# Router logits folded into the first gate chunk, and the chunks of the feed-forward part laid out one to a position

## The chip, the cores and the metric

The kernel runs on one core of one Trainium2 chip. The metric is the device time of one execution in microseconds (us); lower is better. A core has TensorE (PE; its weight loads are listed as PEld), VectorE (DVE), ScalarE (ACT), GpSimd (POOL), and SyncE (SP), which here does nothing but issue DMAs in order.

## The reference

One transformer block on x of 32x64 = 2048 tokens, width 256, all in float32. First comes cross attention: queries from layernorm(x), keys and values from ctx_2048, 16 heads of width 16, every token against all 2048 keys, with queries, keys, values and the softmax weights rounded to 8 bit steps. Its output is projected and added to x with the factor tanh(g_xattn). Then comes a mixture of experts on xn = layernorm of that:

```
shared = (silu(xn @ sh_gate.T) * (xn @ sh_up.T)) @ sh_down.T        # 704 features
logits = xn @ router.T                                              # 8 experts, the best 2 are taken
combine = softmax over the two best, 0 elsewhere
out = sum_e combine[e] * ((silu(gate_e) * up_e) @ down_e.T)         # 176 features per expert
out = out + sigmoid(xn @ shared_gate.T) * shared
x = x + tanh(g_ffn) * out
```

All eight experts are computed for every token, so there are 8*176+704 = 2112 features, which the kernel treats as one wide layer whose gate values are multiplied by a share per token and expert.

## The kernel before, in words

The 2048 tokens are 16 tiles of 128 rows. After a first part (78 us) that makes keys, values and the first queries, the kernel walks through 256 units U = 16*t + s: tile t, head (position) s. `attend(t)` on each engine writes out, by hand, what that engine does at each position s; the engines run these lists in order and meet at semaphores.

A unit goes through all engines. PE makes its scores in two halves of 1024 keys (`scores`, L1014), two positions ahead. DVE keeps each half in the buffer `kept` and finds its maximum (`keep_half`, L801). POOL makes the bias of the exponential (`make_bias`, L525). ACT makes the exponential as 16 bit integers (`exp_row`, L651) into one of three buffers. SP issues two DMA transposes (`turn_ints`, L377), one for each half, into one of six slots; before each it waits for the unit's exponential and for the product that frees the slot (three units earlier). PE multiplies them with the values three positions later (`times_v`, L1054, lag 3). Scores are in the PSUM tensor X (two halves); the other four PSUM banks are FG, FU, FT and OB.

Into these positions the rest of two older tiles is woven. For tile t-1: `normalise_att` (DVE, s=3), `turn_att`, `project_att` (PE, L1072), `residual` and `moments` (DVE, s=6), `normalise_x1` (POOL), `turn_xn2` (PE, L1080), `copy_xn2` (ACT), then `route` (PE, L1087: four matmul records of nine columns), `read_logits` and `top_values` (DVE, L875 to L883), `route` on ACT (L665, L666) and `make_shares` on POOL (L500 to L509). Then come the 2112 features in six chunks of 352, spread over tiles t-1 and t-2: `make_gate` (PE, L1100, into FG), `read_gate` (ACT, L671 and L672), `gate_chunk` (POOL, L517 and L520), `make_up` (PE, L1108, into FU), `h_chunk` (DVE, L891). For tile t-2: five groups of transposes `turn_h` (PE, L1128), `copy_h` (ACT, L679), 17 blocks `down` (PE, L1141, two matmul records for each) and `final` (DVE, L857). Each of FG, FU, `th`, `gate` and `ga` is single, so chunk c+1 of a stage waits for the next stage of chunk c.

The PE positions of the chunks are given by `chunk_slot`: gate at s = 10, 12, 14, 0, 2, 4, up one position later. The positions 6 to 9 hold `turn_h`, most of `down`, `turn_xn2` and `route`. At s=11 POOL makes the shares before it makes the bias of the next unit. After unit 255 three more rounds of the lists (t = 16 to 18) finish tiles 14 and 15; only the last three units' `times_v` is left of the attention in them.

SP's list holds, beside 32 transposes for each tile, `swap_q` (two DMAs, L361), one store of a finished tile (L388) and one load of a residual tile (L383).

Of the kernel before, what the change touches and what calls it, by code (L numbers as in the profile page):

```python
# [21 lines left out]
P = 128  # L22
# [35 lines left out]
def build(nc, x, ctx_in, g_xattn, g_ffn, w_q, b_q, w_kv, b_kv, b_v_cols, w_p, b_p, w_route, w_gate, w_up, w_down, out):  # L58
    stack = ExitStack()
    with stack:  # L60
# [23 lines left out]
        gu_w = sb("gu_w", [P, CH, 2, FEATS], F32)  # L84
# [10 lines left out]
        w_r = sb("w_r", [P, CH, EXPERTS + 1], F32)  # L95
# [4 lines left out]
        half_tgf = sb("half_tgf", [P, 1], F32)  # L100
        id_f = sb("id_f", [P, P], F32)
# [88 lines left out]
        sig = carve(1)  # L190
# [71 lines left out]
        s_lo = sem("logits_made")  # L262
# [16 lines left out]
        N_WL = 5  # L279
        N_GW = 8  # L280
# [8 lines left out]
        def chunk_slot(t, s):  # L289

            if s < 0:
                t, s = t - 1, s + HEADS
            if s % 2 == 1 or 4 < s < 10:
                return -1, 0
            return (t - 1, (s - 10) // 2) if s >= 10 else (t - 2, 3 + s // 2)
# [112 lines left out]
        def _(pool):  # L408
# [60 lines left out]
            def prepare_weights():  # L469
# [4 lines left out]
                chain.inc(pool.tensor_scalar(half_tgf[:, :], tgates[:, 1:2], 0.5, None, ALU.mult))  # L474
                chain.step(pool.tensor_scalar(o_scale[:, :], v_step[:, :], tgates[:, 0:1], INT_UNIT, ALU.mult,
# [20 lines left out]
            def make_shares(n):  # L496
# [3 lines left out]
                chain.inc(pool.tensor_scalar(sig, th_sh, 0.5, 0.5, ALU.mult, ALU.add))  # L500
# [3 lines left out]
                chain.step(pool.tensor_scalar(share, share, half_tgf[:, :], None, ALU.mult))  # L504
                for k in range(2):
                    chain.inc(pool.tensor_scalar(pick[:, EXPERTS * k:EXPERTS * (k + 1)], lanes[:, :],  # L506
                                                 top_f[:, k:k + 1], share[:, k:k + 1], ALU.is_equal, ALU.mult))
                chain.step(pool.tensor_scalar(comb[:, EXPERTS:EXPERTS + 1], sig, half_tgf[:, :], None, ALU.mult))  # L508
# [28 lines left out]
            for t in range(TILES + 3):  # L537
                for s in range(HEADS):
                    n, c = chunk_slot(t, s - 1)
# [4 lines left out]
                    if s == 11 and real(t - 1):  # L544
                        make_shares(t - 1)
# [11 lines left out]
        def _(act):  # L557
# [8 lines left out]
            def load_gate_up(i):  # L566
# [3 lines left out]
                act.dma_start(gu_w[:, m, side, part], (w_up if side else w_gate)[m, :, part]).then_inc(s_gw, 16)  # L570
# [44 lines left out]
            for n in range(TILES + K_LAG):  # L615
# [6 lines left out]
                if n == 2:  # L622
# [4 lines left out]
                    load(w_r[:, :, :], w_route.rearrange("(m p) n -> p m n", p=P), s_wl)  # L627
# [40 lines left out]
            def read_gate(n, c):  # L668
                wait(act, s_ga, CHUNKS * n + c)
                act.wait_ge(s_gm, CHUNKS * n + c + 1)  # L670
                act.activation(th[:, :], FG[:, 0:CHUNK], ACT.Tanh, scale=0.5)  # L671
                act.activation(gate[:, :], FG[:, 0:CHUNK], ACT.Copy).then_inc(s_gr, 1)  # L672

            def copy_h(n, g):
# [5 lines left out]
                               [FT, FT, FG, FU, FG][g][0:rows, 0:P * (b - a)].rearrange(  # L680
                                   "p (b n) -> p b n", b=b - a), ACT.Copy).then_inc(s_hc, 1)

            def attend(t):
                for s in range(HEADS):
                    n, c = chunk_slot(t, s - 1)
# [10 lines left out]
                    if s == 10 and real(t - 1):  # L696
                        route(t - 1)
                    if real(n):
                        read_gate(n, c)
                    if s == 0 and real(t - 2):  # L700
                        copy_h(t - 2, 0)
                    if s == 2 and real(t - 2):
# [5 lines left out]
                    if s == 8 and real(t - 2):  # L708
                        copy_h(t - 2, 3)
                    if s == 9 and real(t - 2):  # L710
# [15 lines left out]
        def _(dve):  # L726
# [167 lines left out]
            def attend(t):  # L894
                for s in range(HEADS):
                    U = HEADS * t + s + 1
                    n, c = chunk_slot(t, s - 2)
# [20 lines left out]
                    if s == 9 and real(t - 1):  # L918
# [14 lines left out]
        def _(pe):  # L933
# [149 lines left out]
            def route(n):  # L1083

                pe.wait_ge(s_x2c, n + 1)
                for m in range(CH):
                    last = pe.matmul(FT[:, 0:EXPERTS + 1], xn2_t[:, bass.ts(m, P)], w_r[:, m, :], start=(m == 0),  # L1087
                                     stop=(m == CH - 1))
                last.then_inc(s_lo, 1)

            def make_gate(n, c):

                wait(pe, s_gr, CHUNKS * n + c)
                if c == 0:
                    wait(pe, s_hc, len(GROUPS) * n)
                pe.wait_ge(s_x2c, n + 1)
                if n == 0 and c == 0:
                    pe.wait_ge(s_gw, 16 * N_GW)
                for m in range(CH):
                    last = pe.matmul(FG[:, 0:CHUNK], xn2_t[:, bass.ts(m, P)],  # L1100
                                     gu_w[:, m, 0, CHUNK * c:CHUNK * (c + 1)], start=(m == 0), stop=(m == CH - 1))
                last.then_inc(s_gm, 1)

            def make_up(n, c):

                wait(pe, s_h, CHUNKS * n + c)
                for m in range(CH):
                    last = pe.matmul(FU[:, 0:CHUNK], xn2_t[:, bass.ts(m, P)],  # L1108
                                     gu_w[:, m, 1, CHUNK * c:CHUNK * (c + 1)], start=(m == 0), stop=(m == CH - 1))
                last.then_inc(s_um, 1)  # L1110

            def turn_h(n, g):

                a, b = GROUPS[g]
                bank = [FT, FT, FG, FU, FG][g]
                done = -(-min(P * b, FEATS) // CHUNK)
                pe.wait_ge(s_h, CHUNKS * n + done)
                if g == 0:
                    pe.wait_ge(s_lc, n + 1)
                if g == 1:  # L1120
                    pe.wait_ge(s_hc, len(GROUPS) * n + 1)
                if g == 2:
                    pe.wait_ge(s_gr, CHUNKS * (n + 1))
                if g == 4:
                    pe.wait_ge(s_hc, len(GROUPS) * n + 3)
# [19 lines left out]
            def attend(t):  # L1145
                for s in range(HEADS):
                    U = HEADS * t + s
                    n, c = chunk_slot(t, s)
                    m, d = chunk_slot(t, s - 1)
# [10 lines left out]
                    if 1 <= U - 1 < TILES:  # L1160
                        project_q(U - 1)
                    if s == 5 and front:
                        project_att(t - 1)
                    if s == 6 and back:
# [101 lines left out]
```

## Time and profile before

| what | value |
|---|---|
| median of 3 runs | 941.07 us (939.65 to 943.84) |
| the profiled execution's own time | 938.94 us |
| its span, first to last instruction | 937.1 us |
| busy in the span: PE, DVE, ACT, POOL | 854.3, 785.9, 727.3, 398.0 us |
| mean granted TensorE clock | 0.965 of full |
| DMA transposes | 512 (q1 in all: 94.2% of the span of 16 DMA engines) |
| first exponential of tile 0, 1, 2, 3 | 78.4, 139.1, 190.0, 241.1 us |
| first exponential of tile 15, last of all | 836.7, 883.5 us |

From tile 3 to tile 14 the first exponentials of neighbouring tiles are 49.2 to 50.4 us apart, 49.6 us on average. Engines overlap, so their busy times don't add up; a busy time near the length of a stage means only that the engine may be what bounds it. Of a matmul the end is modelled, and a busy PE holds some waiting.

### The profile page before, as it was taken

The page shows a single profiled execution, that of the slowest core. Times are in us where ns is not written, and L with a number is a line of the kernel's source. Part 1 is how long each engine was busy: PE and PEld are TensorE (multiplying, and loading weights), DVE is VectorE, ACT ScalarE, POOL GpSimd, SP SyncE. Part 2 cuts the span into 40 slices and gives each one's busy share as a digit, 9 for nine tenths or more (in the row PEclk, how much of TensorE's full clock was granted, in tenths as well). Part 3 has the DMA queues.
Part 4 walks back from the last instruction along what each step waited for, and adds up shares of the span by engine and source line. Part 5 has one row for each costly group of instructions (what it writes and reads, how often), then busy time and mean ns, then how long its engine had stood idle before and what let it go on. Part 6 is the DMA issues. An engine that isn't in the chain of part 4 may idle for free. (4 is left out here: it accounts for less than half of the span.)

```text
span 937.1 us, 21120 instructions
## 1 busy us (share of the span) xinstructions
PE 854.3 (91%) x7504; PEld 501.8 (54%) x7504; DVE 785.9 (84%) x1467; ACT 727.3 (78%) x964; POOL 398.0 (42%) x831
## 2 busy tenths in 40 slices
PE   6866777899999999999999999999999999999998
PEld 5743553445555555555555555555555555555565
DVE  4978999888989898898989898988898989889621
ACT  3665898787879787888888887888887979888722
POOL 3974552333444342534343343333443435243452
PEclk9986997799999999999999999999999999999999
DMA  6695999999999999999999999999999999999900
GB/s 189 181 226 106 183 198 167 170 179 164 180 181 180 184 178 189 176 182 184 182 175 183 184 184 182 172 187 181 187 178 173 191 184 176 177 173 181 183 9 12
DMA packets 580762, 160.43 MB, mean 171 GB/s; under 512 B 559664, under 2 KB 579632, under 8 KB 580656
## 3 DMA queue, kind: packets, MB, share of 16 engines
q1 hardware_dynamic: 576000, 151.85, 94.2%
q10 hardware_dynamic: 4656, 7.22, 2.6%
q8 instruction: 60, 0.98, 0.4%
q14 instruction: 46, 0.38, 0.2%
HBM read 14.30 MB, written 2.10 MB: 17 GB/s over the span
## 5 line engine op out<-in xcount | busy, mean ns | idle before, releaser
L651 ACT ACTIVATE ints<-kept,bias,s_all 128x2048 uint16<-128x2048 f32 x171 | 357.8, 2093 | 85.4 <-DMA turns<-ints 42.1
L801 DVE CUSTOM_DVE_ANT_0 kept<-X,zero,mx 128x1024 f32<-128x1024 f32 x256 | 327.6, 1280 | 42.2 <-DVE mx L801 30.0
L801 DVE CUSTOM_DVE_ANT_0 kept<-X,zero 128x1024 f32<-128x1024 f32 x256 | 311.5, 1217 | 24.7 <-ACT ints L651 15.0
L525 POOL TENSOR_SCALAR bias<-mx,nsq_all 128x1 f32<-128x1 f32 x256 | 69.3, 271 | 419.2 <-DVE mx L801 410.0
L1014 PE MATMUL X<-k_cols,q_cols 64*128 64x512 bf16 x512 | 203.3, 398 | 26.6 <-DVE mx L801 18.3
L1014 PE MATMUL X<-k_cols,q_swap 64*128 64x512 bf16 x512 | 203.3, 398 | 21.8 <-DVE mx L801 20.1
L651 ACT ACTIVATE early<-kept,bias,s_all 128x2048 uint16<-128x2048 f32 x85 | 177.9, 2093 | 38.8 <-POOL bias L525 25.0
L1141 PE MATMUL OB<-d_w,h_both 128*128 128x256 f32 (+1 forms) x544 | 153.5, 400 | 0.0
L1108 PE MATMUL FU<-gu_w,xn_t 128*128 128x352 f32 x384 | 137.2, 480 | 2.2 <-DVE h_both L891 2.1
L1054 PEld LDWEIGHTS OB<-v_rows,turns 128*128 128x128 f16 x2736 | 91.6, 96 | 87.3 <-issue 86.7
L1100 PE MATMUL FG<-gu_w,xn_t 128*128 128x352 f32 x384 | 138.0, 482 | 0.0
L1054 PE MATMUL OB<-v_rows,turns 128*128 128x16 bf16 x2736 | 122.6, 171 | 4.9 <-DVE xr L857 4.6
L1014 PEld LDWEIGHTS X<-k_cols,q_cols 64*128 64x128 bf16 x512 | 47.4, 93 | 117.6 <-issue 67.4
L1014 PEld LDWEIGHTS X<-k_cols,q_swap 64*128 64x128 bf16 x512 | 47.4, 93 | 95.4 <-DVE mx L801 62.4
L1141 PEld LDWEIGHTS OB<-d_w,h_both 128*128 128x128 f32 (+1 forms) x544 | 92.1, 191 | 8.6 <-issue 0.8
L520 POOL TENSOR_TENSOR gates_sb<-gates_sb 128x352 f32<-128x352 f32 x96 | 89.7, 935 | 8.0
L517 POOL TENSOR_SCALAR gates_sb<-gates_sb,small 128x176 f32<-128x176 f32 (+1 forms) x160 | 70.0, 443 | 41.4 <-ACT gates_sb L672 35.5
L891 DVE TENSOR_TENSOR h_both<-gates_sb,FU 128x352 f32<-128x352 f32 x96 | 49.5, 516 | 39.3 <-POOL gates_sb L520 22.5
L1108 PEld LDWEIGHTS FU<-gu_w,xn_t 128*128 128x128 f32 x384 | 65.3, 189 | 25.0 <-DVE h_both L891 4.3
L1100 PEld LDWEIGHTS FG<-gu_w,xn_t 128*128 128x128 f32 x384 | 66.0, 191 | 21.0 <-issue 0.5
L1054 PEld LDWEIGHTS OB<-v_rows,early 128*128 128x128 f16 x1360 | 45.7, 96 | 42.8 <-issue 42.4
L1054 PE MATMUL OB<-v_rows,early 128*128 128x16 bf16 x1360 | 61.0, 171 | 2.0 <-DVE xr L857 2.0
(139 smaller groups left out, 912.1 us busy)
## 6 DMA issues: line engine op xcount, KB each, us to landing
turns<-ints SPq DMA_TRANSPOSE x342, 3.3
k_cols<-kept SPq DMA_DIRECT2D x16, 256.0 KB, 5.1
q_swap<-q_cols SPq DMA_DIRECT2D x32, 128.0 KB, 2.7
early<-early SPq DMA_TRANSPOSE x170, 3.3
gu_w<-in_w_gate ACTq DMA_DIRECT2D x4, 528.0 KB, 5.5
gu_w<-in_w_up ACTq DMA_DIRECT2D x4, 528.0 KB, 6.2
xr<-in_ctx SPq DMA_DIRECT2D x16, 128.0 KB, 3.8
h_both<-in_x ACTq DMA_DIRECT2D x4, 512.0 KB, 5.0
```

The costliest lines, as they stand in the source:

```text
L517: chain.inc(pool.tensor_scalar(th[:, a:b], th[:, a:b], 1.0, comb[:, e:e + 1], ALU.add, ALU.mult))
L520: pool.tensor_tensor(ga[:, :], th[:, :], gate[:, :], ALU.mult).then_inc(s_ga, 1)
L525: pool.tensor_scalar(bias[:, U % 4:U % 4 + 1], mx[:, U % 4, 1:2], nsq_all[:, U // HEADS, U % HEADS:U % HEADS + 1], LN255, ALU.mult, ALU.ad ...
L651: act.activation(E[U % EXPS][:, :], S[U % 2], ACT.Exp, bias=bias[:, U % 4:U % 4 + 1], scale=s_all[:, t, s:s + 1], accum_out=acc_all[:, t, ...
L801: dve.tensor_tensor_reduce(out=S[U % 2][:, HALF * half:HALF * (half + 1)], in0=X[half][:, :], in1=zero[:, :].broadcast_to([P, HALF]), scal ...
L891: dve.tensor_tensor(h_rows[:, CHUNK * c:CHUNK * (c + 1)], ga[:, :], FU[:, 0:CHUNK], ALU.mult).then_inc(s_h, 1)
L1014: last = pe.matmul(X[half][:, bass.ts(g, 512)], q, k_cols[rows, s, bass.ts(half, 512)], start=True, stop=True)
L1054: last = pe.matmul(OB[:, HD * s:HD * s + HD], PT[slot][:, k, :], v_rows[:, kt, HD * s:HD * s + HD], start=(s == 0 and half == 0 and k == 0 ...
L1100: last = pe.matmul(FG[:, 0:CHUNK], xn2_t[:, bass.ts(m, P)], gu_w[:, m, 0, CHUNK * c:CHUNK * (c + 1)], start=(m == 0), stop=(m == CH - 1))
L1108: last = pe.matmul(FU[:, 0:CHUNK], xn2_t[:, bass.ts(m, P)], gu_w[:, m, 1, CHUNK * c:CHUNK * (c + 1)], start=(m == 0), stop=(m == CH - 1))
L1141: pe.matmul(OB[:, C:2 * C], h_cols[0:w, k, :], d_w[0:w, k, :], start=(k == 0 and not real(n + 2)), stop=(k == BLOCKS - 1), skip_group_chec ...
```

## The change

- `w_r` goes; the nine router columns (8 experts and the shared gate) are put in front of the gate weights in one tensor `g_w` [128, 2, 9+2112]; `u_w` holds the up weights. The `route` matmuls on PE go. The first gate chunk makes columns 0 to 361 of FG; DVE reads the logits from FG[:, 0:9], and every gate chunk now stands at columns 9 to 361.
- POOL: the sigmoid's own operation (`sig`) goes; one operation makes the shared share from th_sh with a constant tgf/4. The bias of the next unit is made before the shares at s=11.
- The places of chunks are tables now, one for each stage. PE: gate at s = 9, 12, 15, 1, 3, 5; up at 11, 14, 0, 2, 4, 6. `turn_h` groups stand at 0, 2, 6, 9, 10 of tile t-2's second round (group 4 in FT), `down` blocks at 7 to 14. `read_logits` moves from s=9 to 10, `route` on ACT from 10 to 11.

```
+        GATE_AT = {9: 0, 12: 1, 15: 2, 1: 3, 3: 4, 5: 5}
+        UP_AT = {11: 0, 14: 1, 0: 2, 2: 3, 4: 4, 6: 5}
+        READ_AT = {11: 0, 13: 1, 0: 2, 2: 3, 4: 4, 6: 5}
+        SHARE_AT = {12: 0, 13: 1, 0: 2, 2: 3, 4: 4, 7: 5}
+        H_AT = {13: 0, 15: 1, 1: 2, 3: 3, 5: 4, 8: 5}
...
                     if 2 <= HEADS * t + s + 1 < TILES:
                         normalise_x(HEADS * t + s + 1)
+                    if s == 11 and real(t - 1):
+                        make_shares(t - 1)
+                        spread_shares(t - 1)
...
             def read_gate(n, c):
                 wait(act, s_ga, CHUNKS * n + c)
                 act.wait_ge(s_gm, CHUNKS * n + c + 1)
-                act.activation(th[:, :], FG[:, 0:CHUNK], ACT.Tanh, scale=0.5)
-                act.activation(gate[:, :], FG[:, 0:CHUNK], ACT.Copy).then_inc(s_gr, 1)
+                if c == 0:
+                    act.wait_ge(s_lc, n + 1)
+                made = FG[:, EXPERTS + 1:EXPERTS + 1 + CHUNK]
+                act.activation(th[:, :], made, ACT.Tanh, scale=0.5)
+                act.activation(gate[:, :], made, ACT.Copy).then_inc(s_gr, 1)
...
             def read_logits(n):
 
-                dve.wait_ge(s_lo, n + 1)
-                dve.tensor_copy(logits, FT[:, 0:EXPERTS + 1]).then_inc(s_lc, 1)
+                dve.wait_ge(s_gm, CHUNKS * n + 1)
+                dve.tensor_copy(logits, FG[:, 0:EXPERTS + 1]).then_inc(s_lc, 1)
...
-            def route(n):
-
-                pe.wait_ge(s_x2c, n + 1)
-                for m in range(CH):
-                    last = pe.matmul(FT[:, 0:EXPERTS + 1], xn2_t[:, bass.ts(m, P)], w_r[:, m, :], start=(m == 0),
-                                     stop=(m == CH - 1))
-                last.then_inc(s_lo, 1)
-
             def make_gate(n, c):
...
+                a = 0 if c == 0 else EXPERTS + 1
                 for m in range(CH):
-                    last = pe.matmul(FG[:, 0:CHUNK], xn2_t[:, bass.ts(m, P)],
-                                     gu_w[:, m, 0, CHUNK * c:CHUNK * (c + 1)], start=(m == 0), stop=(m == CH - 1))
+                    last = pe.matmul(FG[:, a:EXPERTS + 1 + CHUNK], xn2_t[:, bass.ts(m, P)],
+                                     g_w[:, m, a + CHUNK * c:EXPERTS + 1 + CHUNK * (c + 1)], start=(m == 0),
+                                     stop=(m == CH - 1))
                 last.then_inc(s_gm, 1)
```

PE's list, without the scores and `times_v` halves that frame it. New order, first half of a position then "/" and second half: s0 up2 / turn_h0; s1 gate3; s2 up3 / turn_h1; s3 gate4; s4 turn_att / up4; s5 project_att / gate5; s6 up5 / turn_h2; s7 down 0-1 / turn_xn2, down 2; s8 down 3-4 / down 5-6; s9 gate0 / turn_h3; s10 down 7-8 / turn_h4, down 9; s11 up0 / down 10; s12 gate1 / down 11; s13 down 12-13 / down 14-15; s14 up1 / down 16; s15 gate2. Chunks 0 to 2 are of tile t-1, `turn_att`, `project_att` and `turn_xn2` too; the rest is of tile t-2. No line of SP's list is in the diff.

## Rows read from the trace of the kernel before

**Rows 1.** Windows by stage: length, busy us of each engine, clock, DMA share

```profile
core 0: us, PE busy (x) PEld busy (x) DVE busy (x) ACT busy (x) POOL busy (x), PEclk, DMA share, GB/s
...
139.00:190.00 51.00, 41.10 (x392) 21.78 (x392) 45.45 (x87) 42.27 (x48) 15.08 (x39) 0.73 0.95 166
190.00:241.00 51.00, 48.67 (x431) 27.35 (x431) 43.78 (x82) 41.71 (x53) 19.70 (x45) 0.97 1.05 176
...
439.50:489.00 49.50, 47.88 (x432) 26.65 (x431) 44.55 (x83) 41.73 (x54) 20.08 (x47) 1.00 1.07 183
...
883.50:937.10 53.60, 47.91 (x265) 33.66 (x263) 8.72 (x24) 16.51 (x36) 21.94 (x39) 1.00 0.18 34
```

**Rows 2.** Timeline of SP's queue in tile 6: start us, us, what, count

```profile
399.11 1.30 SPq L361 DMA_DIRECT2D q_swap<-q_cols  x2
400.52 2.68 SPq L377 DMA_TRANSPOSE early<-early  x2
403.64 5.64 SPq L377 DMA_TRANSPOSE turns<-ints  x4
409.37 2.67 SPq L377 DMA_TRANSPOSE early<-early  x2
412.14 2.67 SPq L377 DMA_TRANSPOSE turns<-ints  x2
414.86 0.57 SPq L388 DMA_DIRECT2D out_y<-xr  x1
415.53 3.34 SPq L377 DMA_TRANSPOSE turns<-ints  x2
```

**Rows 3.** Line L377 from 291.2 to 836.7 us: durations ns min/median/max

```profile
L377 SPq DMA_TRANSPOSE turns<-ints x236: 1231/1290/2259, 291.1 to 835.9; - x118
L377 SPq DMA_TRANSPOSE early<-early x116: 1231/1288/2607, 296.7 to 830.3; - x116
```

**Rows 4.** Timeline: product of unit 98's first half, end of unit 101's exponential

```profile
406.35 0.36 PE L1054 MATMUL OB<-v_rows,early 128*128 128x16 bf16 x8
...
407.24 0.19 ACT L651 ACTIVATION_READ_ACCUMULATOR early<-kept,bias,s_all 128x1 f32 x1
```

**Rows 5.** Waits from 291.2 to 836.7 us, by engine: us, times, longest

```profile
SPq L377 <- PE OB L1054: 221.0, 282, 2.2
...
DVE small L875 <- PE FT L1087: 7.0, 11, 0.9
...
ACT ints L651 <- DMA turns<-ints: 35.1, 35, 2.4
...
PE X L1014 <- DVE mx L801: 11.7, 39, 0.6
```

**Rows 6.** Groups by line and shape, whole span: busy us, mean ns

```profile
L1100 PE MATMUL FG<-gu_w,xn_t 128*128 128x352 f32 x384 | 138.0, 482 | 0.0
...
L1087 PE MATMUL FT<-w_r,xn_t 128*128 128x9 f32 x64 | 9.8, 262 | 0.0
```

**Rows 7.** Timeline around the shares of tile 5 (position 11)

```profile
424.25 2.09 ACT L651 ACTIVATE early<-kept,bias,s_all 128x2048 uint16<-128x2048 f32 x1 [0.93 <-POOL bias L525]
...
428.03 2.09 ACT L651 ACTIVATE ints<-kept,bias,s_all 128x2048 uint16<-128x2048 f32 x1 [0.88 <-POOL bias L525]
```

**Rows 8.** Timeline of the end, tiles 14 and 15

```profile
892.84 0.42 DVE L849 TENSOR_TENSOR att<-OB,small 128x256 f32<-128x256 f32 x1 [1.16 <-PE OB L1054]
...
896.40 0.42 DVE L864 TENSOR_TENSOR xr<-FT,xr 128x256 f32<-128x256 f32 x1 [0.62 <-PE FT L1072]
...
900.39 0.44 PE L1080 MATMUL FT<-id_f,xn 128*128 128x128 f32 x2 [0.74 <-POOL xn L493]
...
903.37 0.51 PE L1087 MATMUL FT<-w_r,xn_t 128*128 128x9 f32 x4
...
905.11 1.35 PE L1100 MATMUL FG<-gu_w,xn_t 128*128 128x352 f32 x4
...
908.75 0.81 POOL L517 TENSOR_SCALAR gates_sb<-gates_sb,small 128x176 f32<-128x176 f32 x2
...
924.15 1.45 PE L1108 MATMUL FU<-gu_w,xn_t 128*128 128x352 f32 x4
...
934.39 0.42 DVE L857 TENSOR_TENSOR xr<-xr,OB 128x256 f32<-128x256 f32 x1 [7.10 <-PE OB L1141]
```

More of the change, by code:

```diff
@@ L278, in build @@
         N_W = 4
-        N_WL = 5
-        N_GW = 8
+        N_WL = 4
+        N_GW = 9
         N_DW = 4
@@ L507, in make_shares @@
                                                  top_f[:, k:k + 1], share[:, k:k + 1], ALU.is_equal, ALU.mult))
-                chain.step(pool.tensor_scalar(comb[:, EXPERTS:EXPERTS + 1], sig, half_tgf[:, :], None, ALU.mult))
+                chain.step(pool.tensor_scalar(comb[:, EXPERTS:EXPERTS + 1], th_sh, 1.0, quarter_tgf[:, :],
+                                              ALU.add, ALU.mult))
                 chain.step(pool.tensor_tensor(comb[:, 0:EXPERTS], pick[:, 0:EXPERTS],
@@ L1106, in make_up @@
                 wait(pe, s_h, CHUNKS * n + c)
+                if c == 0:
+                    wait(pe, s_hc, len(GROUPS) * (n - 1) + 4)
                 for m in range(CH):
[L1108 to L1109 removed]
+                    last = pe.matmul(FU[:, 0:CHUNK], xn2_t[:, bass.ts(m, P)], u_w[:, m, CHUNK * c:CHUNK * (c + 1)],
+                                     start=(m == 0), stop=(m == CH - 1))
                 last.then_inc(s_um, 1)
@@ L1161, in attend @@
                         project_q(U - 1)
+                    if s == 4 and front:
+                        turn_att(t - 1)
                     if s == 5 and front:
                         project_att(t - 1)
-                    if s == 6 and back:
-                        turn_h(t - 2, 2)
+                    if real(n) and s != 5:
+                        make_gate(n, c)
+                    if real(m) and s != 4:
+                        make_up(m, d)
                     if s == 7 and back:
-                        turn_h(t - 2, 3)
+                        down(t - 2, 0, 2)
                     if s == 8 and back:
-                        turn_h(t - 2, 4)
-                        down(t - 2, 5, 7)
-                    if s == 9 and front:
-                        route(t - 1)
-                    if real(n):
-                        make_gate(n, c)
-                    if real(m) and s != 5:
-                        make_up(m, d)
+                        down(t - 2, 3, 5)
+                    if s == 10 and back:
+                        down(t - 2, 7, 9)
+                    if s == 13 and back:
+                        down(t - 2, 12, 14)
                     if U + 2 < UNITS:
@@ L1180, in attend @@
                         times_v(U - LAG, 1)
-                    if s == 3 and front:
-                        turn_att(t - 1)
-                    if real(m) and s == 5:
+                    if real(m) and s == 4:
                         make_up(m, d)
-                    if s == 1 and back:
+                    if real(n) and s == 5:
+                        make_gate(n, c)
+                    if s == 0 and back:
+                        turn_h(t - 2, 0)
+                    if s == 2 and back:
                         turn_h(t - 2, 1)
                     if s == 6 and back:
-                        down(t - 2, 0, 3)
+                        turn_h(t - 2, 2)
                     if s == 7 and front:
@@ L1191, in attend @@
                     if s == 7 and back:
-                        down(t - 2, 3, 5)
+                        down(t - 2, 2, 3)
                     if s == 8 and back:
-                        down(t - 2, 7, 9)
+                        down(t - 2, 5, 7)
                     if s == 9 and back:
-                        down(t - 2, 9, 12)
-                    if 10 <= s <= 14 and back:
-                        down(t - 2, s + 2, s + 3)
-                    if s == 15 and front:
-                        turn_h(t - 1, 0)
+                        turn_h(t - 2, 3)
+                    if s == 10 and back:
+                        turn_h(t - 2, 4)
+                        down(t - 2, 9, 10)
+                    if s == 11 and back:
+                        down(t - 2, 10, 11)
+                    if s == 12 and back:
+                        down(t - 2, 11, 12)
+                    if s == 13 and back:
+                        down(t - 2, 14, 16)
+                    if s == 14 and back:
+                        down(t - 2, 16, 17)
             def turn_v(k):
```

62 lines of the change are left out of this document (32 added, 30 removed).

## The prediction

> **What bounds the kernel now.** I read the windows by stage first [rows 1]. In a full tile (439.5 to 489.0 us) PE is busy 47.88 of 49.5 us, DVE 44.55, ACT 41.73, POOL 20.08. So PE looks like the bound, and DVE is close behind. The window of the end (883.5 to 937.1) has DVE, ACT and POOL mostly idle: there a chain of dependent steps counts, not an engine.
>
> No window lists SP, because issuing DMAs isn't counted as busy. So I opened the timeline of its queue [rows 2]. The reader is to add start and duration in each row and compare with the next start: 409.37+2.67 = 412.04, and the next pair starts at 412.14; that ends at 414.81, the store starts at 414.86, ends at 415.43, and the next pair starts at 415.53. The gaps are 0.05 to 0.1 us. Two transposes with their gap take 2.77 us, whatever the engines do meanwhile. For a tile: 16 pairs at 2.77 = 44.3; the two `q_swap` with gap 1.4; store and residual load at about 0.65 each 1.3; together 47.0. The rest comes from single transposes that take longer, as in the pair of 3.34 at 415.53. By [rows 3] the median of 352 is 1.29 us, the shortest 1.23, the longest 2.6; some 2.5 us a tile of such long ones fill the 49.5.
>
> Is the queue the bound, or does its duration hide a wait? The waits view puts 221.0 us at L377 on PE [rows 5], which speaks against me. Unit 101 decides it [rows 4]: its first transpose starts at 409.37 [rows 2]; the product that frees its slot (unit 98) ended at 406.71 and its exponential at 407.43. Both conditions had been met for 1.94 us, and the transpose still started only when the one before it was through. A duration that is 1.29 at the median with 1.23 as its shortest holds no varying wait. ACT in turn waits 35.1 us for transposed buffers in these 11 tiles, while PE waits for DVE only 11.7 us [rows 5]. I take SP's queue as what sets 49.6 us a tile from tile 3 on; the others have 2 to 8 us of room.
>
> The Trainium skill (Perfetto Trace Analysis, section What "DMA-bound" means) lists as one kind of such a kernel that the issuing engine's track is solid with DMA slices, and says that this is time of making descriptors and not of moving data. [rows 2] look like that. By that rule nothing that TensorE saves in a middle tile would show; by busy time alone all of it would.
>
> **The change, part by part.**
>
> *Route gone, nine columns more.* PE loses four records of 262 ns [rows 6], 0.51 us in a row [rows 8], for each tile. Gate chunk 0 grows from 352 to 361 columns; a chunk takes 1.35 us [rows 8], so 9/352 of it, 0.03 us, is added. DVE's wait at L875 is 7.0 us in 11 tiles [rows 5], 0.64 a tile, and may go. On PE that is -0.48 us, on DVE up to -0.64, for each tile. In tiles 3 to 15 both lie beside SP's queue: worth 0. If that cover weren't there they would be worth about 0.5 x 13 = 6 us.
>
> *New places.* The PE order spreads the same `down`, `turn_h` and chunk work. Between the halves of scores the positions hold 1.4 to 2.4 us of other work: s5 is the fullest with 2.4 (`project_att`, gate5), as the old s5 was with up5. For SP only two things count: the exponential before the transpose, the product three units earlier. Both stay ahead as long as no position takes 1.9 us more than the queue's pace. ACT's heaviest position is now s11: exponential 2.28 (2.09+0.19) [rows 4, 7], two short ones 0.4, `read_gate` 0.9, `copy_h` of the last group 0.3, together 3.9 against 2.77 of the queue: 1.1 of the 1.94 us is used up. But the old kernel had the same interval there: 424.25 to 428.03 is 3.78 us [rows 7], as the bias came behind the shares on POOL. The change puts that bias in front. One delay goes, one of the same size comes: 0. At both ends: -0.5 us a tile if SP gets its few gaps back, +0.5 if the slack fails.
>
> *The first tiles.* The windows of t=1 and t=2 are 51.0 us each [rows 1], 1.4 us over 49.6 each. In the first the granted clock is 0.73 of full, so for part of it TensorE was at the lower of its two levels, where route's saving counts up to double. Here SP isn't full, and PE and the chunks can matter. At most 2.8 us can be had; I take half, -1.4 (bounds -2.8 and +1). Tile 0 and the part ahead of it are not touched, except that the nine router columns come as one more load counted with the gate weights, needed only at position 9 of t=1: 0.
>
> *POOL.* One operation less (`sig`) before the shares, about 0.2 us; a constant made once. Hidden in the middle, counted in the end.
>
> *The end.* Start: the product of unit 255 and the normalisation at 892.84 [rows 8], set by the last transposes, so fixed. (1) PE now has `turn_h1` (0.6) and gate4 (1.4) between that product and `turn_att`, where it had up4 (1.4). Also gate4 of tile 14 stands one position later and its h chunk on DVE comes before the residual: gate4 done at about 894.1, `copy_att` and `read_gate` until 895.8, POOL 1.5 until 897.35, h 0.5 until 897.9. The residual starts at 897.9, not 896.40 [rows 8]: +1.5. POOL gives 0.6 back, as the last gate chunk of tile 14 no longer stands in front of the normalisation. `turn_xn2`: +0.9. (2) From `turn_xn2` (900.39) to the end of route (903.88) it was 3.5 us [rows 8]. Now: 0.4, five `down` blocks at about 0.5, and gate chunk 0 with 1.4: 4.3, so +0.8. (3) From logits to the first multiply on POOL (908.75) [rows 8]: -0.2 for `sig`, +0.3 as ACT copies group 3 of h before its two short operations: +0.1. (4) From there to up5 at 924.15 it was 15.4 us for five rounds. gate2 now stands behind up1 and five `down` blocks (12 to 16): the second round gets 0.6 longer, and the next ones go gate, `turn_h`, up in PE's order and differ by -0.2, +0.4: +0.8. (5) From up5 to the last residual sum (934.39) the same blocks are left: 0. Sum +2.6 us. Bounds: 0, if the DVE order of (1) doesn't bite and PE's gaps take up (2) and (4); +5, if each delay of a chunk is passed on in full.
>
> **Sum.** 0 (tiles 3 to 15) - 1.4 + 2.6 = +1.2 us. On the profiled execution's 938.94 that is 940.1; it is 2.1 below the median 941.07, so on the median's footing 942.3.
>
> **Rivals.**
>
> A: TensorE sets the pace. For: 47.88 of 49.5 busy [rows 1]. Against: [rows 2, 4]. Each tile would lose at least 0.48 us, over 14 tiles 7 us, and with the waits for DVE and the positions evened out about 2 us, 28 us: 913 to 935, say 920. 13%.
>
> B, slower: position 11 on ACT. If the bias for the next unit is late all the same (it waits for DVE's maximum, which now has the logits and the top two at s10 ahead of it, 0.9 us), the 3.9 us and that add up, the slack of 1.94 reaches zero, and SP idles 0.5 to 1 us in each of 14 tiles, which it can't make good: +7 to +14, so 949 to 956, say 951. It decides from the point where an exponential ends after the queue is free. For: little slack. Against: the interval was as long before [rows 7], and the half position of DVE is covered by PE's lead of two units. 10%.
>
> C, faster: the queue is the bound, but the early tiles give all their 2.8 us and the shortened POOL work and the even order shorten the end by 3 instead of lengthening it: 935.5. 7%.
>
> **How the numbers follow.** The forecast, 942, has 70%; its own range is 937 to 947, from -2.8+0 to -1.4+5 and the spread of the runs shown. 0.5% (4.7 us) is about what a measurement of this kernel tells from no change. Faster than 936.4: nearly all of A, half of C, 0.02 of the forecast: 0.18. Slower than 945.8: nearly all of B, 0.05 of the forecast: 0.14. Same: 0.68. The range 934 to 949 leaves out most of A and half of B.
>
> **What would show it.** In the profile after: windows of full tiles still about 49.6 us, with PE's busy time 0.5 lower and ACT's wait for transposes longer; SP's queue with the same 2.77 us pairs without a gap; no L1087; the wait of DVE at the logits copy near 0 in the middle. In the end: the residual of tile 15 about 1.5 us later and the last product 2 to 3 us later against the last exponential. Wrong would be the whole of it if full tiles come at 49 us or less: then the transposes were waiting for PE inside their durations.

## The result, and the profile after

The changed kernel takes 946.07 us (median of 13 runs, 941.12 to 951.2), the kernel before 938.32 us beside it (13 runs). The ratio is 1.008, 95% interval 1.006 to 1.010: 0.8% slower. I had forecast 942 and no change. The time is inside my range of 934 to 949, but the kernel got 7.8 us slower beside the kernel before, where my sum said 1.2, and I had given "slower than 945.8" a chance of only 0.14.

The stages between first exponentials, from the timelines (us). The second profile after is of the same kernel, timed again as e6:

| stage | before | after | after, second profile |
|---|---|---|---|
| up to the first exponential | 78.4 | 81.9 | 80.2 |
| tile 0 | 60.7 | 61.1 | 60.8 |
| tiles 1 and 2 | 102.0 | 101.2 | 100.7 |
| tiles 3 to 14 | 595.6 | 600.9 | 600.3 |
| tile 15 (15 units) | 46.8 | 46.2 | 46.0 |
| end, from the last exponential's start | 53.6 | 54.6 | 55.3 |

The loss is in the full tiles and a little in the end. Windows of the profile after (columns as in [rows 1]: length; busy us of PE, PEld, DVE, ACT, POOL; clock; DMA share; GB/s):

```profile
195.00:244.20 49.20, 46.71 (x427) 25.84 (x427) 43.74 (x82) 41.95 (x54) 19.48 (x44) 1.00 1.08 182
443.40:493.40 50.00, 48.76 (x428) 26.64 (x428) 44.60 (x83) 42.16 (x54) 19.59 (x45) 0.97 1.04 179
891.30:945.90 54.60, 48.22 (x256) 33.13 (x255) 8.81 (x25) 16.20 (x36) 21.48 (x38) 1.00 0.18 33
```

A full tile is 50.0 us where it was 49.5 [rows 1]. SP's queue in the tile before that one, the counterpart of [rows 2] (start, us, what):

```profile
413.81 2.78 SPq L380 DMA_TRANSPOSE early<-early  x2
416.68 2.72 SPq L380 DMA_TRANSPOSE turns<-ints  x2
419.45 0.58 SPq L391 DMA_DIRECT2D out_y<-xr  x1
420.13 2.63 SPq L380 DMA_TRANSPOSE turns<-ints  x2
422.85 2.90 SPq L380 DMA_TRANSPOSE early<-early  x2
425.85 5.42 SPq L380 DMA_TRANSPOSE turns<-ints  x4
431.32 0.57 SPq L386 DMA_DIRECT2D xr<-in_x  x1
```

Again each row starts 0.05 to 0.1 us after the end of the one above (413.81+2.78 = 416.59, next 416.68). The queue is as full as before. Over tiles 3 to 14 the 384 transposes take 526.3 us (527.3 in the second profile) where they took 522.1, and the queue's idle time beyond the usual gap of 0.09 us is 4.9 (3.5) instead of 3.5 us, all summed over the single records of the trace. The line's durations from 291.2 to 836.7 us, as [rows 3]:

```profile
L380 SPq DMA_TRANSPOSE turns<-ints x232: 1231/1292/2648, 295.1 to 835.0; - x116
L380 SPq DMA_TRANSPOSE early<-early x117: 1231/1292/2605, 291.3 to 836.4; - x117
```

The median is what it was, 1.29 us. The added time is in the long transposes: those over 1.4 us add 31.4 and 32.1 us to the median in the two profiles, where they added 27.6.

Waits of the same kernel from 295 to 845 us (us, times, longest), beside [rows 5]: the wait of DVE for the logits is gone, the one of ACT for transposed buffers stays, and PE waits more for DVE (20.7 where it was 11.7), as work taken from an engine that doesn't set the pace returns as waiting.

```profile
ACT ints L662 <- DMA turns<-ints: 39.0, 39, 2.7
...
PE X L1028 <- DVE mx L815: 20.7, 45, 1.4
```

One more row changed, which my prediction had looked at for the first tiles alone: the granted clock. It is 0.97 in the full tile above and was 1.00 in [rows 1]. Here is the fall inside that tile, and two waits of PE just ahead of it, around `turn_att`:

```profile
444.00:456.20 12.20, 11.75 (x114) 6.30 (x112) 11.56 (x22) 11.38 (x15) 4.54 (x11) 1.00 1.15 190
456.20:459.00 2.80, 2.01 (x24) 1.22 (x25) 2.63 (x6) 2.39 (x6) 0.58 (x2) 1.00 0.92 162
459.00:462.40 3.40, 3.40 (x17) 1.57 (x16) 2.88 (x6) 3.29 (x3) 1.43 (x3) 0.50 1.06 201
```

```profile
456.48 0.39 PE L1028 MATMUL X<-k_cols,q_cols 64*128 64x512 bf16 x1 [0.44 <-DVE mx L815]
...
457.95 0.39 PE L1028 MATMUL X<-k_cols,q_cols 64*128 64x512 bf16 x1 [0.51 <-DVE mx L815]
```

PE was busy 11.75 of 12.20 us, then 2.01 of 2.80, and then it had the lower of its two levels (0.50 of full) for 3.4 us. Tiles 3 to 14 have three such falls in this profile and one in the second, and none in the kernel before. Over all runs the mean granted clock is 0.956 here (13 runs) and 0.9655 for the kernel before (35 runs beside e1). The longest run, 951.2 us, has the lowest clock of the 13, 0.948; the shortest, 941.12 us, the highest, 0.963. In the full tiles the falls explain little of the loss, though: the three tiles with one take 50.4 us on average, the nine without 50.0, and the second profile has 50.0 for both.

### The profile page after: what moved, and what is told of

The parts are those of the page before. It is cut to its first block, busy times and chain, and to the rows that moved or that the text cites. A ratio compares the mean times of both kernels' runs of the same rounds, so it can differ in the third digit from the quotient of the medians.

```text
span 945.9 us, 20993 instructions
## 1 busy us (share of the span) xinstructions
PE 854.6 (90%) x7440; PEld 494.9 (52%) x7440; DVE 784.2 (83%) x1467; ACT 729.6 (77%) x964; POOL 394.8 (42%) x816
## 4 chain that ended last, share of the span: by engine, by line
PE 43%; DVE 21%; issue 13%; DMA 12%; ACT 5%; POOL 4%; SPq 1%; ACTq 0%; DVEq 0%; POOLq 0%
DVE kept L815 16%; PE OB L1154 9%; PE X L1028 9%; PE OB L1068 7%; PE FU L1118 7%; DMA turns<-ints 6%; PE FG L1107 5%; DMA early<-early 4%; ACT ints L662 2%; DMA xr<-in_ctx 1%; DVE h_both L905 1%; ACT early L662 1%; PE X L966 1%; PE FT L1086 1%; DVE mx L815 1%
## 5 line engine op out<-in xcount | busy, mean ns | idle before, releaser
L662 ACT ACTIVATE early<-kept,bias,s_all 128x2048 uint16<-128x2048 f32 x85 | 177.9, 2093 | 40.3 <-DMA early<-early 20.7
L1118 PE MATMUL FU<-u_w,xn_t 128*128 128x352 f32 x384 | 141.0, 491 | 2.2 <-DVE h_both L905 2.2
L1107 PE MATMUL FG<-g_w,xn_t 128*128 128x352 f32 (+1 forms) x384 | 138.8, 484 | 0.0
L1028 PEld LDWEIGHTS X<-k_cols,q_swap 64*128 64x128 bf16 x512 | 47.6, 93 | 102.0 <-DVE mx L815 52.8
L1154 PEld LDWEIGHTS OB<-d_w,h_both 128*128 128x128 f32 (+1 forms) x544 | 90.2, 189 | 7.4 <-issue 0.8
L1118 PEld LDWEIGHTS FU<-u_w,xn_t 128*128 128x128 f32 x384 | 66.5, 193 | 26.0 <-DVE h_both L905 4.6
L905 DVE TENSOR_TENSOR h_both<-gates_sb,FU 128x352 f32<-128x352 f32 x96 | 48.9, 510 | 35.1 <-POOL gates_sb L527 28.6
L1107 PEld LDWEIGHTS FG<-g_w,xn_t 128*128 128x128 f32 x384 | 65.9, 191 | 22.0 <-issue 1.1
L1068 PE MATMUL OB<-v_rows,early 128*128 128x16 bf16 x1360 | 61.1, 171 | 1.1 <-DVE xr L871 0.6
```

The costliest lines, as they stand in the source:

```text
L662: act.activation(E[U % EXPS][:, :], S[U % 2], ACT.Exp, bias=bias[:, U % 4:U % 4 + 1], scale=s_all[:, t, s:s + 1], accum_out=acc_all[:, t, ...
L905: dve.tensor_tensor(h_rows[:, CHUNK * c:CHUNK * (c + 1)], ga[:, :], FU[:, 0:CHUNK], ALU.mult).then_inc(s_h, 1)
L1028: last = pe.matmul(X[half][:, bass.ts(g, 512)], q, k_cols[rows, s, bass.ts(half, 512)], start=True, stop=True)
L1068: last = pe.matmul(OB[:, HD * s:HD * s + HD], PT[slot][:, k, :], v_rows[:, kt, HD * s:HD * s + HD], start=(s == 0 and half == 0 and k == 0 ...
L1107: last = pe.matmul(FG[:, a:EXPERTS + 1 + CHUNK], xn2_t[:, bass.ts(m, P)], g_w[:, m, a + CHUNK * c:EXPERTS + 1 + CHUNK * (c + 1)], start=(m ...
L1118: last = pe.matmul(FU[:, 0:CHUNK], xn2_t[:, bass.ts(m, P)], u_w[:, m, CHUNK * c:CHUNK * (c + 1)], start=(m == 0), stop=(m == CH - 1))
```

## The experiments

What the trace didn't tell was why the queue takes longer when no line of SP's list has changed. The tensors are laid one behind the other. The router columns make the gate weights 72 bytes a partition longer, `w_r` goes, and `quarter_tgf` comes; with sizes rounded up to 32 bytes this moves `early` by 96 bytes and `ints` and `turns` by 32. These are the sources and targets of the transposes. I planned the experiments by the place within 128 bytes; the table gives it within 256 bytes, from the compiled programs, because only that tells e7 and e2 apart. The last column counts the full tiles in which the clock fell as above:

| kernel | early, ints, turns mod 256 | q1's share x span, us | tiles 3 to 14, us | tiles with a fall |
|---|---|---|---|---|
| before | 128, 192, 192 | 882.7 | 595.6 | 0 |
| after, two profiles | 224, 224, 224 | 892.9, 897.2 | 600.9, 600.3 | 3, 1 |
| e1 (before, moved) | 160, 224, 224 | 886.0 | 598.8 | 1 |
| e11 (before) | 128, 192, 0 | 884.6 | 597.8 | 1 |
| e10 (before) | 128, 0, 64 | 822.0 | 593.9 | 1 |
| e7 (before) | 128, 0, 0 | 821.7 | 591.6 | 0 |
| e9 (router merged, old places) | 0, 0, 0 | 785.9 | 620.6 | 5 |
| e2 (after) | 0, 0, 0 | 791.3 | 591.4 | 3 |

**e1 and e2: addresses alone.**

```
-        d_w = sb("d_w", [P, BLOCKS, C], F32)
+        pad32 = sb("pad32", [P, 8], F32)
+        d_w = sb("d_w", [P, BLOCKS, C], F32)
```

e1 has this edit in the kernel before, e2 in the changed one.

> The kernel before, unchanged but for one unused tensor of 32 bytes a partition placed ahead of d_w. It moves d_w, early, ints, turns and all that follows by 32 bytes, so that these start 32 bytes past a multiple of 64, as they do in the changed kernel (there by the 72 bytes of router columns in front of the gate weights). Theory ALIGNMENT (the transposes read ints and early and write turns and early; at such addresses their queue is slower): slower than the kernel before by 4 to 8 us, full tiles 50.0 us instead of 49.6, the queue's long transposes adding up to more. Theory ORDER (the new places of the chunks cost the time): no change, within 1 us. Theory END AND CLOCK (only the end after the last exponential and the first 80 us differ): no change.

> The changed kernel with the same unused 32 bytes ahead of d_w, by which d_w, early, ints and turns start on multiples of 64 again, as in the kernel before; the order and the router columns are those of the changed kernel. Theory ALIGNMENT: the loss of 7.8 us shrinks to the end's part, 1 to 3 us over the kernel before. Theory ORDER: still 6 to 9 us slower than the kernel before. Theory END AND CLOCK: still slower by 6 to 9.

e1: 941.91 us, ratio to the kernel before 1.0017 (0.9997 to 1.0037); its tiles 3 to 14 are 3.2 us longer, less than the 4 to 8 expected, and not clear in the total. Nor do longer transposes make the 3.2 us: the 384 of them take 521.3 us (522.1 before). Most of it is in one tile, in which the clock fell; it takes 51.7 us where the same tile took 49.2. Of e1, the tile ahead of it and that tile:

```profile
341.50:391.40 49.90, 47.86 (x432) 26.66 (x431) 44.28 (x83) 41.66 (x54) 19.71 (x45) 1.00 1.07 180
391.40:443.10 51.70, 49.22 (x432) 27.43 (x431) 44.46 (x83) 41.67 (x54) 19.71 (x45) 0.97 1.01 175
```

So having `ints` and `turns` where the changed kernel has them costs the old order next to nothing. e1 leaves `early` at 160, though, where the changed kernel has 224.

e2: 936.74 us, ratio 0.9968 (0.9952 to 0.9985). With 32 unused bytes the changed kernel is faster than the kernel before. In the pages' line of the transposes' queue (packets, MB, share of 16 engines), first e1, then e2:

```profile
q1 hardware_dynamic: 576000, 151.85, 94.2%
```

```profile
q1 hardware_dynamic: 576000, 151.85, 84.6%
```

The same packets and bytes take 84.6% of a shorter span instead of 94.2%. The line's durations and the landings of e2 show it in the queue: 1.26 where it was 1.29 us, landing in 2.8 where the changed kernel had 3.4 us.

```profile
L381 SPq DMA_TRANSPOSE turns<-ints x236: 1231/1260/2850, 291.9 to 833.1; - x118
L381 SPq DMA_TRANSPOSE early<-early x119: 1232/1259/2573, 289.7 to 835.8; - x119
DMA to landing us min/median/max: 2.7/2.8/5.3
```

That the theory expected e2 still 1 to 3 us slower than the kernel before was wrong: the kernel before isn't at its best addresses either, which e7 is about.

**e3: is TensorE the bound?** `make_up` with `for m in range(1)`, on the kernel before.

> The kernel before with the up matmuls on the first half of the width only: two of four matmul records go, some 0.68 us for each of 6 chunks, 4.1 us of TensorE for each tile. The up values lack the second half of their sum. My forecast's theory (SP's queue sets the pace of tiles 3 to 15): full tiles stay at 49.6 us within 0.3, the queue without gaps, the total 0 to 5 us lower, from tiles 1 and 2 and the end. Rival TENSORE BOUND: 4.1 us less in each of 14 tiles, down to DVE's 47 us at least, so 35 us or more lower in total.

The kernel leaves out half of the sum of the up values, and with it 31 us of TensorE's work in the window below. 935.79 us, ratio 0.996 (0.994 to 0.9979). Windows from 291.2 to 836.7 us, kernel before, then e3:

```profile
291.20:836.70 545.50, 525.27 (x4741) 293.29 (x4741) 487.35 (x903) 458.02 (x584) 217.22 (x495) 1.00 1.07 181
```

```profile
291.20:836.70 545.50, 494.03 (x4598) 268.46 (x4596) 486.73 (x901) 457.03 (x583) 217.29 (x493) 1.00 1.07 181
```

The other engines' numbers stand nearly still. Tiles 3 to 14 take 595.8 us against 595.6. The end got shorter, 50.9 against 53.6 us, and tile 15 and tile 2 by 1.4 and 1.5 us. TensorE, busy 96% of a tile, sets nothing there.

**e5: SP's queue relieved.** `swap_q`, `store` and `load_residual` of tiles 1 on are issued by ACT after `exp_row` at s = 2, 6 and 10, and dropped from SP's list.

```
                     if real(t):
                         exp_row(t, s)
+                    side_dmas(t, s)     # swap_q(t+1) at 2, store(t-3) at 6, load_residual(t) at 10
```

> The kernel before with the two q_swap DMAs, the store and the residual load of each tile issued by ACT instead of SP, at about the same positions (s=2, 6, 10). SP's queue then holds only transposes: 2.7 us less in it for each tile, while ACT gets 4 issues. Theory SP's QUEUE: full tiles fall from 49.6 to 47.5 to 48.5 us (then PE with 47.9 busy is next), 15 to 28 us lower in total. Rival TENSORE BOUND or ACT as the next bound: no change, or slower, as ACT's issues push the exponentials back.

935.06 us, ratio 0.9955 (0.9935 to 0.9975): 4 us, not 15 to 28. A tile is 49.3 us. SP's queue in it:

```profile
408.92 2.95 SPq L377 DMA_TRANSPOSE early<-early  x2
411.97 5.48 SPq L377 DMA_TRANSPOSE turns<-ints  x4
417.60 2.89 SPq L377 DMA_TRANSPOSE early<-early  x2
```

2.7 us a tile left the queue, 2.4 came back: transposes over 1.4 us went from 48 to 80 of 384 and add 46.5 us instead of 27.6, and the queue idles 17.6 instead of 3.5 us beyond the usual gaps. So there is a second bound right behind the issuing, which my forecast did not know. I took it for the 16 DMA engines that move the packets, whose share is 1.07 in the window above. That is argued and not shown, and e8 speaks against it as the only one: there the share is 0.98 and the relief gives no more. The waits name another candidate. Of e5 from 291.2 to 836.7 us, the kernel before having 35.1 in the first of these rows and 26.6 in the second:

```profile
ACT ints L637 <- DMA turns<-ints: 21.4, 20, 2.7
...
ACT ints L637 <- POOL bias L511: 32.2, 51, 2.0
```

ACT waits less for transposed buffers and more for the bias, which waits for VectorE's maximum.

**e6 to e9: the change at better addresses.** e6 is the changed kernel again. e7 is the kernel before with 64 unused bytes ahead of `ints`. e9 is the kernel before with the router merged (as in the change's diff, with `read_logits` at s=10 and ACT's `route` at s=11), but the old places, the shares ahead of the bias, and padded to 128. e8 is e2 with e5's edit.

> The changed kernel itself once more, in one row with the three kernels beside it. In its two forms so far the time went from 946.1 to 936.7 us by 32 unused bytes alone. Theory ADDRESS (ints, turns and early start 96 bytes past a multiple of 128 here, on one in the kernel with the pad): again 0.6 to 1.0% slower than the kernel before, full tiles about 50.0 us, small packets of the transposes 24 ns in the mean against 21. Rival CHIP (the loss of the first measurement was one chip's): within 0.3% of the kernel before.

> The kernel before with 64 unused bytes ahead of ints, so that ints and turns start on multiples of 128 (before: 64 past one; early lies on one in both). Order and router are those of before. Theory ADDRESS: packets in the mean 21 ns as in the changed kernel with the pad, the shortest usual transpose 1.26 us instead of 1.29, and some 3 us faster than the kernel before; then order and router columns are worth nothing by themselves. Rival ORDER GAINS (the new places win 3 us once addresses are equal): no faster than the kernel before, within 1 us.

> The changed kernel with the 32 byte pad, and q_swap, store and residual load issued by ACT instead of SP. Theory DMA ENGINES (with addresses on 128 the engines have 11% of room, and SP's issue slots become the bound): the relief that gave 4 us on the kernel before gives 12 to 25 us here, full tiles 48.0 to 48.7, total 915 to 928 us. Rival NEXT BOUND (PE and DVE in step hold the tile at 49 us anyway): 932 to 937, no more than the 4 us seen on the kernel before.

> The kernel before with the router columns merged into the gate weights (route gone, logits read at s=10, ACT's route at s=11) but gate, up, turn_h and down at their old places, the shares ahead of the bias as before; ints, turns and early on multiples of 128. Theory ADDRESS: the same as the kernel before with addresses on 128, within 2 us, since TensorE's work is not what bounds it; the end 0 to 1.5 us longer. Rival PLACES (the places, not the router, make the end longer and the middle shorter): middle like the kernel before, end like before, so within 1 us of the kernel before at 128 too, but the changed kernel with the pad differs from both by more than 2 us.

e6: 945.18 us, ratio 1.0067 (1.0042 to 1.0092), so the loss came again in another row of runs. e7: 934.92 us, ratio 0.9952 (0.9930 to 0.9974). Its lines:

```profile
q1 hardware_dynamic: 576000, 151.85, 88.2%
```

```profile
L378 SPq DMA_TRANSPOSE turns<-ints x236: 1231/1262/2759, 291.1 to 835.8; - x118
L378 SPq DMA_TRANSPOSE early<-early x118: 1232/1278/2468, 295.1 to 833.5; - x118
```

e7 and e2 have all three tensors on multiples of 128, one with the old order and router, one with the new: tiles 3 to 14 take 591.6 and 591.4 us, and the ratios, 0.9952 and 0.9968, differ by less than their intervals. I took this for equal addresses, and it isn't: `early` starts 128 bytes past a multiple of 256 in e7 and on one in e2 and e9. Landings of the transposes of `early` alone, from 300 to 840 us, in e7 and then in e9, which has the old places as e7 has:

```profile
DMA to landing us min/median/max: 3.0/3.3/5.3
```

```profile
DMA to landing us min/median/max: 2.7/2.8/5.0
```

So e2 has the better address for a third of its transposes and is no faster. Moving the other two thirds gave 4.0 us in tiles 3 to 14 (before to e7); if this third gives half of that, which is an estimate, the new order costs some 2 us there that e2 hides. No run has both orders at the same three addresses with everything else equal.

e9: 964.98 us, ratio 1.0272 (1.0231 to 1.0314), where I had expected no change. Tiles 3 to 14 take 620.6 us, and SP's queue is idle for 35.8 of them beyond its usual gaps. Of the waits from 300 to 840 us:

```profile
ACT ints L655 <- POOL bias L526: 42.6, 52, 3.2
POOL small L501 <- ACT small L670: 31.9, 10, 5.1
```

With the logits made by the gate chunk, ACT's `route` comes behind the exponential of position 11. POOL waits for it ahead of the shares, up to 5.1 us, and the bias of the next unit stands behind the shares, so the next exponential waits too. Of its timeline:

```profile
433.96 0.57 SPq L384 DMA_DIRECT2D xr<-in_x  x1
434.62 2.60 SPq L378 DMA_TRANSPOSE early<-early  x2
439.28 1.23 SPq L378 DMA_TRANSPOSE turns<-ints  x1
```

From 437.22 to 439.28 the queue stands: 2.06 us that it can't make good. This run doesn't separate the places of the chunks from the order of bias and shares; the waits speak for the latter. They are also only half of it: the seven full tiles without a fall of the clock take 50.6 us on average (e7: 49.3 for all twelve), which makes 15 of the 29 us over e7; the five tiles with a fall take 52.4 to 54.8 us and hold the other 14.

e8: 930.65 us, ratio 0.9922 (0.9895 to 0.9948). The gain over e2's ratio is 0.5%, as on the kernel before, far from the 12 to 25 us of the theory; the rival with the next bound was nearly right, its 932 to 937 a little too high. Its nine full tiles without a fall of the clock take 48.4 us, the three with one 49.9 to 50.3 us.

**e10 and e11: source or target.** Pads of 64 bytes ahead of and behind `ints` (e10), or only between `ints` and `turns` (e11), in the kernel before.

> The kernel before with 64 unused bytes ahead of ints and 64 behind it: the sources of two of three exponentials (ints) start on a multiple of 128, the targets (turns) stay 64 past one. Theory SOURCE (reading at such addresses costs): packets 22.0 ns in the mean as with both on 128, tiles 3 to 14 together 591 to 592 us. Theory TARGET (writing costs): 23.8 ns and 595.6 us as in the kernel before.

> The kernel before with 64 unused bytes between ints and turns: the targets start on a multiple of 128, the sources stay 64 past one. Theory SOURCE: 23.8 ns and 595.6 us for tiles 3 to 14 as in the kernel before. Theory TARGET: 22.0 ns and 591 to 592 us.

e10: 937.08 us, ratio 0.9951 (0.9922 to 0.9981). e11: 938.09 us, ratio 0.9988 (0.9957 to 1.0020). Queue lines of the pages, e10 and then e11, and of each one line of durations:

```profile
q1 hardware_dynamic: 576000, 151.85, 87.2%
```

```profile
q1 hardware_dynamic: 576000, 151.85, 94.5%
```

```profile
L379 SPq DMA_TRANSPOSE turns<-ints x235: 1231/1262/2521, 290.9 to 836.0; - x118
```

```profile
L378 SPq DMA_TRANSPOSE turns<-ints x234: 1231/1288/2452, 291.1 to 835.0; - x117
```

For `ints` the address of the source decides and the target's doesn't; of `early` source and target always moved together. Mean duration of the transposes' small packets from 300 to 840 us, counted in the trace: before 23.9 ns, e1 23.8, e11 23.9, e10 21.8, e7 22.0, e2 21.0, e9 20.8; the changed kernel 24.2 and 24.3. e10's middle, 593.9 us, is 2 us over the 591 to 592 expected, e11's 597.8 over 595.6 by as much. Each has one tile with a fall of the clock, 51.0 us where the same tile took 49.3 in the kernel before, and 52.2 where it took 50.0: that is where the 2 us lie.

**e12 and e13: with both bounds eased.** e12 is e7 with e5's edit; e13 is e8 with e3's.

> The kernel before (old places, route kept) with ints and turns on multiples of 128 and q_swap, store and residual load issued by ACT: the two gains without the change. If the lighter and more even TensorE order begins to pay once the queue has room, this is 2 us or more slower than the changed kernel with the same two (930.65), so 932.5 to 935. Rival: the order is still worth nothing and its longer end costs 1 to 2 us: 927 to 930.

> The changed kernel with addresses on 128 and the side DMAs on ACT, and the up matmuls on the first half of the width only (the up values lack the second half of their sum): 4.1 us of TensorE less for each tile. If the transposes (engines and queue) still set the pace, tiles 3 to 14 stay at 586 us within 2. If TensorE, in step with VectorE, has become the bound, they fall by 10 us or more.

e12: 929.64 us, ratio 0.9879 (0.9848 to 0.9910): 1.2% faster than the kernel before, with the old order. e8 was timed in another row; by the ratios e12 is not slower. So the new order doesn't pay with the queue relieved either, not in the total. In the full tiles it might: e12 has no fall of the clock and 49.0 us a tile, e8 48.4 in the tiles without one, but e8 has the better place of `early` too. e13: 915.30 us, ratio 0.9727 (0.9681 to 0.9773); tiles 3 to 14 take 574.6 us where e8 takes 585.9, 0.9 us a tile. The kernel again leaves out half of the up values' sum. The theory of TensorE as the bound had asked for 10 us or more and got 11.3; but a tile gives back 0.9 us for 4.1 us less of TensorE's work (the figure of the expectation; e3's windows show 31 us less busy in 11 tiles, 2.8 a tile), so it has begun to count there and is not the only bound.

## Why the prediction was right or wrong

**The bound: right, by half.** The queue that never idles, read from [rows 2 to 4], held: e3 took 6% of TensorE's busy time away and moved the full tiles by 0.2 us in 596. Rival A (920) is out. But I took the time of a transpose as a constant of the queue. It changes with the source's address (1.26 or 1.29 us at the median), and through the long ones, which I had booked as 2.5 us a tile "of the rest" without asking what makes them. e5 shows them going from 48 to 80 when the issuing is relieved, and the tile getting only 0.3 us shorter.

**Tiles 3 to 15 "worth 0": the step that failed.** It was +5.3 and +4.7 us in tiles 3 to 14. What is shown: 32 unused bytes in the changed kernel take the loss away (e2, 591.4 us), so the term that I put at nothing depends on where the transposes' buffers lie, and I had listed the new tensors only by what is computed from them. What is not shown is that the move made the loss. The kernel before with `ints` and `turns` at the changed kernel's addresses (e1) doesn't have it: its transposes take 521.3 us in all, and its extra time is in one tile with a fallen clock. What is left is the place of `early` (224 here, 160 in e1), or the new order with its router; no run has the old order with `early` at 224, or the new order at the addresses of the kernel before. Nor does the queue's own sum settle it: e3, at the addresses of the kernel before, has long transposes that add 32.3 us, as many as the changed kernel's, and yet tiles as short as before. My bound of +0.5 us a tile held the size (0.4 a tile), but that was luck: I had it for the slack at position 11 failing, and the queue's idle time doesn't show that.

**The first tiles: the number fits, the cause isn't shown.** Forecast -1.4 us, measured -0.8 and -1.3 for tiles 1 and 2. Tile 2 alone went from 51.1 to 49.2 and 48.5, tile 1 from 50.9 to 52.0 and 52.1. But e11, with the old order and router, has 100.5 us for the two tiles, and e10 99.9, so the profile that I started from has a long tile 2 (51.1 us; 49.4 and 49.0 in these). And tile 1 got longer, where I had counted route's saving double for the low clock. In the changed kernel's first profile TensorE has the lower level for 37.5 us in a row from 148.4 us on, in the kernel before for 27.4 us in two stretches from 146.9.

**The end: direction right, size too large.** Forecast +2.6, measured +1.1 and +1.8. The last exponential starts at 883.5 in the kernel before and at 891.3 after. From the timeline of the end after, beside [rows 8]:

```profile
900.36 0.42 DVE L863 TENSOR_TENSOR att<-OB,small 128x256 f32<-128x256 f32 x1 [3.61 <-PE OB L1068]
...
905.51 0.42 DVE L878 TENSOR_TENSOR xr<-FT,xr 128x256 f32<-128x256 f32 x1
...
908.99 0.44 PE L1094 MATMUL FT<-id_f,xn 128*128 128x128 f32 x2 [0.59 <-POOL xn L497]
...
911.42 1.38 PE L1107 MATMUL FG<-g_w,xn_t 128*128 128x361 f32 x4
912.84 0.17 DVE L889 COPY small<-FG 128x9 f32<-128x9 f32 x1 [1.62 <-PE FG L1107]
...
917.52 0.80 POOL L524 TENSOR_SCALAR gates_sb<-gates_sb,small 128x176 f32<-128x176 f32 x2
...
933.29 1.45 PE L1118 MATMUL FU<-u_w,xn_t 128*128 128x352 f32 x4 [0.84 <-DVE h_both L905]
...
943.31 0.42 DVE L871 TENSOR_TENSOR xr<-xr,OB 128x256 f32<-128x256 f32 x1 [7.54 <-PE OB L1154]
```

Counted from the last exponential: the residual at 14.2 instead of 12.9 (+1.3, forecast +1.5); `turn_xn2` at 17.7 instead of 16.9 (+0.8, forecast +0.9); the logits read at 21.55 instead of 20.4 (+1.1, forecast +1.7: gate chunk 0 began 2.4 us after `turn_xn2`, not 2.9, as I had counted each `down` block at 0.5 and they take less without scores between them); the first multiply on POOL at 26.2 instead of 25.3 (+0.95, forecast +1.8); up5 at 42.0 instead of 40.7 (+1.3, forecast +2.6). The five rounds of chunks got 0.4 us longer, not 0.8.

**Up to the first exponential: no term.** +3.5 and +1.8 us in the two profiles, which is much of what the first profile lost. This part is scatter: it ranges from 76.7 to 86.1 us over nine profiles of kernels with the old order, mean 80.2, and from 80.1 to 81.9 over five with the new, mean 80.8.

**Rival B** (SP's slack gone at position 11) is not what happened: the queue's idle time rose by 1.4 us in 12 tiles, the two tiles with the most of it, 1.4 and 1.0 us, are tiles with a fall of the clock, and in the second profile it didn't rise. e9 is that rival's mechanism made real, in its steady part. Putting the bias ahead of the shares is what keeps the change from it, as far as the waits tell.

## What to carry to other kernels

Read the queue that issues DMAs as an engine: add start and duration row by row; if nothing is left between them, work saved elsewhere comes back as waiting. When a diff adds, removes or resizes a tensor, write down the addresses of the buffers behind it that DMAs read, for 32 bytes moved the changed kernel by 1%. Compare orders only between kernels whose buffers lie alike, and check that by a power of two larger than the one you believe in: on multiples of 128 mine seemed alike, on multiples of 256 they weren't. And read the granted clock tile by tile before you call 2 us scatter.

## What the runs showed of the hardware that I had not expected

- A DMA transpose (256 KB, from SBUF to SBUF) whose source starts on a multiple of 256 bytes of its partition lands in 2.8 to 2.9 us at the median in the kernels where SP issues all DMAs, `ints` in e7, e10, e2 and e9, `early` in e2 and e9. With the source 128, 160, 192 or 224 bytes past one it is 3.3 to 3.4 us. Multiples of 128 are not enough: `early` lay on one in the kernel before, in e7 and in e10, and landed in 3.3 us in each. With it goes q1's time: 791 us in e2 and 786 in e9, with all sources on a multiple of 256, but 822 in e7 and e10, with `early` 128 past one. Moving the targets of `ints` alone changed nothing that can be told (e11, 884.6 against 882.7 us).
- The issue of a transpose on SP is 1.26 us at the median with such sources and 1.28 to 1.29 without, and never under 1.23. About one in eight takes 1.4 us or more, up to 3.0 us; with SP otherwise free it is one in five (e5). What starts these long ones wasn't tried.
- Less work on TensorE can lower its clock. The mean over the runs of a kernel is 0.956 to 0.959 for the changed kernel (first row, e6, e2, e8), 0.958 for e9, 0.960 for e3 and 0.956 for e13, and 0.965 to 0.966 for all that keep TensorE's work as it was. In the full tiles it shows as single stretches of 3.4 us (6.8 in two of e9's) at 0.50, and ahead of each of them the trace has waits of PE, as above. In the old order a tile with one was 1.7 to 2.5 us longer than the same tile of the kernel before (e1, e10, e11); in e3 and in the changed kernel's second profile it wasn't longer than the others.
